# The causal-mask matmul of the first two diagonal key chunks, narrow or full width

**Trace summary.** One profiled execution on the slowest core, in us unless ns is written; L12 is line 12 of the kernel. 1 busy time (PEld: TensorE's weight loads), 2 busy tenths in 40 slices (PEclk: granted clock), 3 DMA queues, 4 the chain that ended last, 5 costly groups with the idle time before them and its releaser, 6 DMA issues.

```text
span 3827.1 us, 44696 instructions; the slowest of 8 cores (3817.1 to 3827.1 us)
## 1 busy us (share of the span) xinstructions
PE 3525.8 (92%) x17058; PEld 1532.2 (40%) x17058; DVE 543.8 (14%) x1444; ACT 1171.0 (31%) x1475; POOL 87.8 (2%) x140
## 2 busy tenths in 40 slices
PE   1888779999999799999989999989999999999998
PEld 0343333323223344444434444444444444444444
DVE  1445444322211200000110000011000001000000
ACT  1333456788888421111131011113110112210110
POOL 2111000000000000000000000000000000000000
PEclk8999889999999899999999999989999999999999
DMA  7232124242420444444354444345444444444443
GB/s 213 97 116 98 64 56 111 67 111 56 133 67 23 138 160 154 145 156 152 131 164 155 154 150 149 143 152 175 140 151 150 154 144 142 157 152 152 155 153 123
DMA packets 191917, 503.74 MB, mean 132 GB/s; under 512 B 95329, under 2 KB 96481, under 8 KB 153826
## 3 DMA queue, kind: packets, MB, share of 16 engines
q1 hardware_dynamic: 181666, 467.20, 37.6%
q0 software_dynamic: 10048, 33.69, 2.3%
HBM read 467.16 MB, written 33.69 MB: 131 GB/s over the span
## 4 chain that ended last, share of the span: by engine, by line
PE 89%; DMA 3%; ACT 3%; issue 2%; DVE 1%; SPq 1%; POOL 0%; ACTq 0%; DVEq 0%; POOLq 0%
PE pf L107 72%; PE pav L107 9%; PE psc L107 8%; ACT ptb L107 1%; DMA xbuf<-wqk 1%; DMA wb<-w_w 1%; PE pb L107 1%; DVE xn_fm L107 1%; SPq L107 1%; DMA xbuf<-wv 0%; ACT xn_tm L107 0%; ACTq L107 0%; DMA out<-xbuf 0%; ACT ksq L107 0%; POOL wqk_bf L107 0%
## 5 line engine op out<-in xcount | busy, mean ns | idle before, releaser
L107 PE MATMUL pf<-abuf,wbh 128*128 128x512 bf16 x5120 | 1113.6, 380 | 13.8 <-DVE abuf L107 9.2
L107 PE MATMUL pf<-bbuf,wbh 128*128 128x512 bf16 x4096 | 884.7, 379 | 4.8 <-ACT bbuf L107 4.8
L107 PEld LDWEIGHTS pf<-abuf,wbh 128*128 128x128 bf16 x5120 | 501.2, 98 | 616.9 <-issue 22.0
L107 ACT ACTIVATE ptb<-psc,mbp 128x1024 bf16<-128x1024 f32 (+3 forms) x640 | 590.4, 1008 | 137.3 <-PE psc L107 134.1
L107 PEld LDWEIGHTS pf<-bbuf,wbh 128*128 128x128 bf16 x4096 | 400.5, 98 | 489.0 <-issue 6.6
L107 PE MATMUL pf<-xn2fm,wb 128*128 128x512 bf16 x2048 | 450.3, 383 | 30.4 <-DMA wb<-w_w 29.4
L107 PE MATMUL pav<-ptb,vb 128*65 128x512 bf16 x1280 | 389.1, 390 | 1.1 <-ACT ptb L107 0.6
L107 ACT ACTIVATE abuf<-pf,c_sh 128x512 bf16<-128x512 f32 x128 | 88.2, 689 | 801.0 <-PE pf L107 801.0
L107 ACT ACTIVATE bbuf<-pf,c_sh 128x512 bf16<-128x512 f32 x128 | 88.2, 689 | 766.2 <-PE pf L107 766.1
L107 PEld LDWEIGHTS pf<-xn2fm,wb 128*128 128x128 bf16 x2048 | 201.9, 99 | 277.9 <-issue 41.5
L107 DVE TENSOR_TENSOR xbuf<-pf,xbuf 128x128 f32<-128x128 f32 x128 | 28.3, 284 | 1998.2 <-PE pf L107 1998.2
(11 more groups left out here) (60 smaller groups left out, 1084.9 us busy)
## 6 DMA issues: line engine op xcount, KB each, us to landing
wbh<-w_h SPq DMA_DIRECT2D x256, 1024.0 KB, 5.4
wb<-w_w SPq DMA_DIRECT2D x256, 256.0 KB, 2.9
wbh<-w_w SPq DMA_DIRECT2D x32, 1024.0 KB, 5.8
xbuf<-x_kv SPq DMA_DIRECT2D x8, 2048.0 KB, 10.7
xbuf<-x_q SPq DMA_DIRECT2D x8, 2048.0 KB, 12.5
v_sp<-vstage POOLq DMA_DIRECT2D x32, 260.0 KB, 4.5
vb<-v_sp SPq DMA_DIRECT2D x8, 1040.0 KB, 10.2
xbuf<-wqk SPq DMA_DIRECT2D x16, 512.0 KB, 4.9
```

What stands on the lines that cost most here:

```text
L107: ins = getattr(g, meth)(*args, **kw)
```

**Old kernel.**

| | us |
|---|---|
| Time, median of 2 runs (3829.14 to 3829.47) | 3829.31 |
| Profiled execution, its own time | 3828.69 |
| Its span on the slowest core | 3827.1 |
| TensorE matmul busy | 3525.8 (92%) |
| ScalarE busy | 1171.0 (31%) |
| VectorE busy | 543.8 (14%) |
| Mean granted TensorE clock, that core | 0.971 |

**Reference program.**

```python
x = x + attn(layernorm(x))
#   scores = q @ k.T / 8; scores = where(causal, scores, min)
#   out = softmax(scores) @ v        B=4, S=4096, 16 heads of 64
x = x + ffn(layernorm(x))
#   h = silu(x w1) * (x w2); h = gelu(h h1); h = gelu(h h2); y = h w3
#   1024 -> 4096 -> 4096 -> 4096 -> 1024
```

**Patch.** For the chunks with `aw == 0` (`rel` 0 and 1, 2 chunks of each of 32 pairs), the split form is no longer taken. They fall to the branch for whole banks: one score matmul of 512 columns for each head in place of one of 384 and one of 128, and a mask matmul of 512 columns for each head in place of one of 128. The numbers that it adds beyond column 128 are zero. The order of the two heads in the bank pair stays A, B. All else is as before.

```diff
                 aw = 128 * (rel // 2) if masked else 0
                 bw = aw + 128
                 kbt = kb[(g * 8 + hp) % 3]
-                if masked and bw < 512:
+                if masked and aw > 0 and bw < 512:
                     for rt, bb in ((0, bA), (64, bB)):
                         on("tensor", "matmul", bb[:, bw:512], kbt[rt:rt + 64, c * 128:(c + 1) * 128],
                            q_fm[rt:rt + 64, hp, g * 512 + bw:(g + 1) * 512], start=True, stop=True)
```

**After the run.** The edit hardly moved the run time (+0.43%).

The kernel became slightly slower. The ratio of the times to those of the kernel before is 1.0043, with a 95% interval of 1.0028 to 1.0058; on 3829.3 us that is 16.5 us (10.7 to 22.2). The others of the kernel after took 3842.51, 3844.30, 3844.59, 3857.28 and, the profiled one, 3853.9 us. Their median, 3844.6 us, lies 14.9 us above that of the kernel before in the same series (3829.7 us).

The account below looks back on a forecast made before the run. The prediction took ScalarE as the bound in unmasked chunks and TensorE from the diagonal chunks on; 13.4 us (groups 1 to 3) plus 2.5 us (group 0) made 15.9 us, trimmed a little to 3844 us, range 3836 to 3850 us.

Parts of the forecast that it names:

- ScalarE and TensorE are even up to these chunks, and TensorE takes over two chunks earlier: Attention loop, groups 1 to 3: both engines even at about 1.01 us a chunk; TensorE becomes the bound two chunks earlier.
- One reading: Attention loop before the change: from the third diagonal chunk on, ScalarE waits for the scores, so TensorE is the bound.
- The price of the mask, 2 x 0.28 us for each of 24 pairs: First two diagonal chunks, groups 1 to 3: each goes from about 1.01 to 1.29 us on TensorE, 13.4 us in all.
- Merging the scores gains nothing: First two diagonal chunks: merging 384 and 128 score columns gains nothing, 0.33 us against 0.32 us.
- Group 0 pays 0.31 us a pair, and its second mask hides: Group 0: first mask delays the first exponential about 0.31 us, second hides under TensorE's 0.81 us wait; eight pairs, 2.5 us.
- The little that I took off: Attention pairs: a little off the 15.9 us sum, since two score banks let ScalarE run ahead one chunk, some pairs absorbing part.
- The strongest way to no slowdown: At the switch to TensorE: queued work already holds the slack, fewer waits and a higher clock follow; time stays about 3829 us.

**Why the prediction was right.**

**The main cause.** The mask matmul of the first two diagonal chunks was widened from 128 to 512 columns, which keeps TensorE 0.33 us longer in each (0.45 in place of 0.12 us until the next matmuls), and a chunk with the narrow mask had left it only about 0.03 us to spare. So such a chunk takes 1.29 us in place of 1.01 us. By the pairs' lengths that is 0.55 us for each of 24 pairs, and 0.34 us for the 8 of group 0, 16.1 us together, where the kernel lost 14.9 us by the medians and 16.5 us by the ratio. With the wide mask alone, the scores left split, the kernel took 1.0038 times as long (1.0017 to 1.0058) and each pair of heads was as long as with the whole change (34.80 against 34.79 us in the last group, 34.24 before). With the scores merged alone a pair took 34.23 us, as before.

**ScalarE and TensorE are even up to these chunks, and TensorE takes over two chunks earlier: right.** I had read that unmasked chunks follow ScalarE at 1.01 us each and that a chunk with a full-width mask costs TensorE 1.29 us. After the change the two chunks' scores begin 1.29 us apart, and ScalarE, which had no gap there, waits 0.22 and 0.18 us for them. Even is right for a chunk with the narrow mask, which left TensorE about 0.03 us; an unmasked chunk left it 0.16 us. One reading was off by a chunk: the wait of 0.18 us before an exponential of 768 columns stands ahead of the fourth diagonal chunk and not of the third, whose exponential is the last of the 23 without a gap. It cost the forecast nothing, since the third chunk takes 1.09 us before and after alike.

**The price of the mask, 2 x 0.28 us for each of 24 pairs: right.** I had summed 13.4 us. The pairs grew by 0.56, 0.56 and 0.55 us. The two wide masks hold the next matmuls back by 0.45 us (1054.36 to 1054.81) and two narrow ones by 0.12 us, 0.32 to 0.33 us for 2 x 384 columns; of this 0.28 us show, the rest, 0.04 to 0.05 us, was TensorE's small wait for ScalarE. The granted clock was 1.00 in these stretches before and after. The Trainium skill gives in "TensorE: Matmul & The Clock Gate", Back-to-back issue gap, 518 cycles for an isolated matmul of 512 columns and 134 for one of 128, at 2.4 GHz; an estimate from it is 2 x 0.16 = 0.32 us. The trace agrees, with 0.32 to 0.33 us.

**Merging the scores gains nothing: right.** I had argued it from 0.33 and 0.32 us up to the mask. Merged alone, the change gave 3830.5 and 3830.6 us against 3829.3 us at the least for the kernel before.

**Group 0 pays 0.31 us a pair, and its second mask hides: right.** A pair there went from 10.59 to 10.93 us. With the wide mask on the first chunk alone it was 10.90 us, and TensorE still waited 0.81 us for the first exponential, as before; with both masks it waited 0.50 us. So the second mask went into that wait, but for 0.03 us.

**The little that I took off: wrong, and small.** The sum was 15.9 us, and I forecast 14.7 because ScalarE might run ahead by a chunk and absorb part. It absorbed nothing: the first wide chunk alone made ScalarE wait 0.22 us and the attention 8.6 us longer. The untrimmed sum stands beside 16.4 us in the attention. The time itself cannot judge a trim of 1.2 us: the ratio gives 16.5 us and the medians 14.9 us, so that 3844 us lies near the median of 3844.6 us says nothing for the trim.

**The strongest way to no slowdown did not come.** It held that slack at the switch or a higher clock would pay. The clock did not rise: 0.99 of full speed was granted over groups 1 to 3 before and after (core 4). And the slack was too small. TensorE takes 0.32 us from the scores of an unmasked chunk to the values' matmuls and, in chunks where it waits for nothing, 0.53 us from there to the next scores, 0.85 of the chunk's 1.01 us, which leaves it 0.16 us. The narrow mask uses 0.12 us of that, the wide one needs 0.45 us. As many extra columns as the change adds, laid as zeros over six unmasked chunks of each pair in the last two groups, made these groups only 0.6 us longer together, and a pair 0.03 to 0.05 us: each of the six took 0.12 us and fitted. TensorE is busy 92% of the kernel, and still its columns cost almost nothing while they fit into a chunk's slack, and nearly their full time beyond it. No run put a full-width mask on an unmasked chunk; an estimate from the same rows is 0.32 + 0.45 + 0.53 = 1.30 us, about 0.3 us of loss there too.

**What to carry to other kernels.**

Where two engines share a loop, price a change by the iteration in which it falls, and by the slack which that iteration leaves the engine: here the same TensorE columns cost 0.55 us a pair when two chunks carried them, which had 0.03 us to spare each, and 0.05 us or less when six chunks with 0.16 us each did. The engine's busy share says nothing of this. Here 128 matmuls fewer brought no gain, because the columns grew; compare start-to-start intervals of the two forms, which can stand side by side in the trace already, as they did here. A constant mask should cover only the columns in which it is not zero, above all where it takes more than the iteration's slack.

**What the runs showed that I had not expected.**

Splitting the score matmul of 64 rows into 384 and 128 columns is free: 0.33 us for four matmuls against 0.32 us for two. And the two score buffers gave no cushion against one late chunk. With only the first diagonal chunk widened, its scores began at 1050.75 us and its mask ended at 1051.67 us, and ScalarE started on it 0.16 us after that, at 1051.83 us; the exponential before had ended at 1051.61 us. From the start of its scores that is 0.86 us until the exponential before ends, and the wide mask needs 0.32 + 0.60 + 0.16 = 1.08 us; the excess of 0.22 us is ScalarE's wait.

The narrow mask needs 0.33 + 0.28 + 0.16 = 0.77 us, but the 0.09 us between are no cushion either. ScalarE in the kernel before, from the exponential of the first diagonal chunk on, whose scores began at 1078.56 us (core 1):

```profile
1079.33 3.04 ACT L107 ACTIVATE ptb<-psc,mbp 128x1024 bf16<-128x1024 f32 x3
```

It began 0.77 us after its scores and 0.09 us before the record of the exponential ahead of it ended (1079.42 us): consecutive exponentials overlap a little, and a late one loses the overlap too. So ScalarE's waits of 0.22 and 0.18 us understate the loss. From one exponential's start to the next, by the median of all pairs and cores in groups 1 to 3, the change adds 0.31 us ahead of the first diagonal chunk and 0.28 us ahead of the second, takes 0.04 us off ahead of the third, and moves no other by more than 0.01 us: 0.55 us, the growth of a pair. With the first chunk alone widened it is the 0.31 us alone.
